# A transformer tower on one core: causal zeros and inverse roots moved to GpSimd, quantised activations kept split in SBUF

## What was changed

In the first attention the causal product is gone: after each exponential GpSimd writes zeros where the key lies behind the query, and the values wait for that (`masked`). VectorE's Newton steps for the inverse roots are gone: VectorE writes the variances, GpSimd raises them to the power -0.5 between its zeros of groups 1 and 2. The two token products of a batch become one, with a weight tensor whose other half is zero. VectorE's order changes at the end of its body. In the FFN the gate stage splits the integers once and keeps both parts of all batches in SBUF; silu and prod read them there. In silu the rounded sigmoid is written over the sigmoid. Four weights are turned in the top-k stage and no longer in the setup.

```diff
 # first attention, gpsimd
+                def causal(at, g4):
+                    for n in (2 * g4, 2 * g4 + 1):
+                        wait(pool, S["exp_ready"], at.count(PR, n + 1))
+                        pool.sem_inc(S["pool_waited"], 1)
+                        diagonal = e[:, n % 4].rearrange("p h (b q) -> p (h b) q", q=T)[:, :, 0:P]
+                        g.affine_select(out=diagonal, in_=diagonal, pattern=[[0, 4], [1, P]], base=0, channel_multiplier=-1,
+                                        compare_op=ALU.is_ge, fill=0.0).then_inc(S["masked"], 1)
...
+                def roots(n, i0, i1):
+                    wait(pool, S["var_ready"], n)
+                    c = slice(i0 * KT, i1 * KT)
+                    g.tensor_tensor(norm.y[:, c], norm.var[:, c], power[:, c], ALU.pow).then_inc(S["root_ready"], 1)
+
+                def body(at):
...
+                    if has_this:
+                        causal(at, 0)
+                        h1_copied(at)
+                        causal(at, 1)
+                    roots(at.count(1, 3), 0 if has_last else 1, 2 if has_second else 1)
+                    if has_this:
+                        causal(at, 2)
+                    if has_this:
+                        causal(at, 3)
 # first attention, tensor
-                    for kt in range(KT):
-                        ins = mm(psB[:, kt, :], featT[:, kt, :], G.tok_wT[:], start=True, stop=True)
-                    ins.then_inc(S["h0_summed"], 1)
+                    mm(flat(psB[:]), featT[:], flat(G.tok_both[:]), start=True, stop=True).then_inc(S["h0_summed"], 1)
...
-                    for h in range(4):
-
-                        ins = mm(psS[:, h, :].rearrange("p (b q) -> p b q", q=T)[:, :, 0:P],
-                                 G.identb[:], G.causal[:].unsqueeze(1).broadcast_to([P, 2, P]),
-                                 start=False, stop=True, skip_group_check=True)
-                        if h % 2 == 1:
-                            ins.then_inc(S["scored"], 1)
+                    ins.then_inc(S["scored"], 1)
 
                 def values(at, g):
-                    wait(pe, S["exp_ready"], at.count(PR, 2 * g + 2))
+                    wait(pe, S["masked"], at.count(PR, 2 * g + 2))
 # first attention, vector
+                def variances(i0, i1):
+                    c = slice(i0 * KT, i1 * KT)
+                    v.tensor_scalar(norm.var[:, c], norm.aggr[:, c, 1], EPS, None, ALU.add).then_inc(S["var_ready"], 1)
...
                     if has_next:
+                        wait(dve, S["root_ready"], at.count(1, 2))
                         norm0(nxt)
...
-                    if has_last or has_second:
-                        norm.roots(steps, v, 0 if has_last else 1, 2 if has_second else 1)
-                    if has_last:
-                        norm1(last)
+                    variances(0 if has_last else 1, 2 if has_second else 1)
                     if has_this:
                         added(this, 0)
                     if has_last:
+                        wait(dve, S["root_ready"], at.count(1, 3))
+                        norm1(last)
                         x2_largest(last)
 # products of gate, silu and prod
-            for w, x in ((w_hi, x_hi), (w_hi, x_lo), (w_lo, x_hi)):
+            for w, x in ((w_hi, x_hi), (w_lo, x_hi), (w_hi, x_lo)):
 # gate, vector
+                def low(at):
+                    wait(dve, S["hi_ready"], at.count(1, 1))
+                    v.tensor_tensor(at.columns(G.x_lo, DH * T), xi[:, at.slot], at.columns(G.x_hi, DH * T),
+                                    ALU.subtract).then_inc(S["lo_ready"], 1)
 # silu and prod, tensor
-                    wait(pe, S["lo_ready"], at.count(1, 1))
 # silu and prod, scalar
-                    if at.j is not None or at.off + 1 < NB:
-                        split_high(at.plus(1), act, a, S, G, xhl)
 # silu and prod, vector
-                    if at.j is not None or at.off + 1 < NB:
-                        split_low(at.plus(1), dve, v, S, G, xhl)
 # silu, the sigmoid's buffer
-        sq = tmp("sq", [P, 2, N], I32)
+        sq = sig[:].bitcast(I32)
```

More of the change, by code:

```diff
@@ L193, in setup_phase @@
         ffn_int = tmp("ffn_int", [P, FF * D // P], I16)
-        l1_nat = [tmp(f"l1_nat{i}", [P, DH, D]) for i in range(7)]
+        l1_nat = [tmp(f"l1_nat{i}", [P, DH, D]) for i in range(3)]
         nblk = FF * D // P // QBLK
@@ L256, in _ @@
                 sp.dma_start(G.w_score[:], w_score.partition_broadcast(P)).then_inc(small_in, 16)
+                sp.wait_ge(bias_in, 16)
+                sp.wait_ge(act_ev, 1)
+                sp.wait_ge(both_zero, 1)
+                for kt in range(KT):
+                    sp.dma_start(G.tok_both[64 * kt:64 * kt + RAW + 1, kt], G.tok_wT[:]).then_inc(both_in, 16)
                 sp.wait_ge(feats_ready, 1)
@@ L518, in attn0_phase @@
         norm = Norm(tmp, 2)
+        power = tmp("power", [P, 2 * KT])
         largest = tmp("largest", [P, NB])
@@ L566, in _, with h1_copied @@
                 pool.wait_ge(S["init"], 1)
+                g.memset(power[:], -0.5).then_inc(S["init"], 1)
+                pool.wait_ge(S["init"], 2)
                 g.memset(xv[:].rearrange("p s k h d -> p (s k h) d")[:, :, HD:HD + 1], 1.0).then_inc(S["init"], 1)
-                def body(at):
+                def causal(at, g4):
[5 more added lines that the diff above has]
+                                        compare_op=ALU.is_ge, fill=0.0).then_inc(S["masked"], 1)
+                def h1_copied(at):
                     wait(pool, S["h0_ready"], at.count(1, 1))
@@ L576, in body @@
                     g.tensor_copy(h1[:, at.slot], h0[:, at.slot]).then_inc(S["h1_begun"], 1)
-                over_batches(pool, body, 3, 1)
+                def roots(n, i0, i1):
[3 more added lines that the diff above has]
+                def body(at):
+                    has_this = at.j is not None or at.off < NB
+                    has_second = at.j is not None or at.off + 2 < NB
+                    has_last = at.j is not None or at.off > 0
+                    if has_this:
[7 more added lines that the diff above has]
+                        causal(at, 3)
+                roots(1, 1, 2)
+                roots(2, 1, 2)
+                over_batches(pool, body, 3, 2)
+                body(At(NB))
                 pool.wait_ge(S["amax_ready"], 1)
                 g.partition_all_reduce(G.scale[:, 0:1], amax[:, 0:1], P, RMAX).then_inc(S["init"], 1)
-                pool.wait_ge(S["init"], 3)
+                pool.wait_ge(S["init"], 4)
             @block.tensor
@@ L623, in scores @@
                                 r = slice(32 * h, 32 * h + 32)
-                                mm(psS[:, h, o0:o0 + T - q0], qk[r, g % 2, 0, k0:k0 + P], qk[r, g % 2, swapped, q0:T],
-                                   start=k0 == 0 and swapped == 0, stop=False, skip_group_check=True)
-                    for h in range(4):
-                        ins = mm(psS[:, h, :].rearrange("p (b q) -> p b q", q=T)[:, :, 0:P],
-                                 G.identb[:], G.causal[:].unsqueeze(1).broadcast_to([P, 2, P]),
-                                 start=False, stop=True, skip_group_check=True)
-                        if h % 2 == 1:
-                            ins.then_inc(S["scored"], 1)
+                                ins = mm(psS[:, h, o0:o0 + T - q0], qk[r, g % 2, 0, k0:k0 + P], qk[r, g % 2, swapped, q0:T],
+                                         start=k0 == 0 and swapped == 0, stop=swapped == 1, skip_group_check=True)
+                    ins.then_inc(S["scored"], 1)
                 def values(at, g):
-                    wait(pe, S["exp_ready"], at.count(PR, 2 * g + 2))
+                    wait(pe, S["masked"], at.count(PR, 2 * g + 2))
                     if g % 2 == 0:
@@ L730, in qk_copied @@
                     wait(act, S["qk_turned"], at.count(G4, g + 1))
-                    wait(act, S["scored"], at.count(PR, 2 * g - 2))
+                    wait(act, S["scored"], at.count(G4, g - 1))
                     a.copy(qk[:, g % 2], psQ[:, 0:2]).then_inc(S["qk_ready"], 1)
                 def exps(at, g):
+                    wait(act, S["scored"], at.count(G4, g + 1))
+                    wait(act, S["valued"], at.count(G4, g - 1))
                     for pr in range(2):
                         n = 2 * g + pr
-                        wait(act, S["scored"], at.count(PR, n + 1))
-                        wait(act, S["valued"], at.count(G4, g - 1))
-                        a.activation(e[:, n % 4], psS[:, 2 * pr:2 * pr + 2, 0:384], ACT.Exp,
+                        a.activation(e[:, n % 4, :, 0:384], psS[:, 2 * pr:2 * pr + 2, 0:384], ACT.Exp,
                                      scale=ATT_SCALE).then_inc(S["exp_ready"], 1)
@@ L870, in _ @@
                     norm.moments(steps, v, 1, h0[:, n])
-                    norm.roots(steps, v, 1, 2)
+                    variances(1, 2)
                     if n == 0:
```

(62 more changed lines are left out.)

46 lines of the change are left out of this document (16 added, 30 removed).

## What the kernel has to compute

```python
h = tok(x)                       # 64 x 256 ids -> 57 features -> 256 channels
h = h + attn0(layernorm(h))      # q = k = v = input, 16 heads of 16, causal softmax
h = h + ffn(layernorm(h))        # weights 4 bits by blocks, activations rounded to 16 bits
h = h + attn1(layernorm(h), ...) # top-64 keys per head
h = h + mix(layernorm(h), ...)   # sigmoid(xr Wr) * (relu(xk Wk)^2 Wv)

# attn0:  w = where(causal, q k^T / 4, lowest); softmax(w) v
# ffn:    x = act_qdq(x)                                 # one scale for the whole tensor
#         up, gate = act_qdq(x Wu^T), act_qdq(x Wg^T)
#         gate = act_qdq(gate * u16(sigmoid(gate)))
#         return act_qdq(gate * up) Wd^T
```

## Baseline

| what | us |
|---|---|
| median of 3 runs | 3528.23 |
| the profiled execution, its own time | 3528.36 |
| its span in the trace | 3526.6 |

### Profiler output for the unedited kernel

The page is one execution under the profiler, slowest core; times in us unless marked ns, Lnnn a source line. Parts: engine busy times, 40 slices in busy tenths (PEclk is TensorE's granted clock), DMA queues, the critical chain, the costliest instruction groups (busy, mean ns, idle before and its releaser), DMA issues. The chain is left out here.

```text
span 3526.6 us, 103077 instructions
## 1 busy us (share of the span) xinstructions
PE 3091.0 (88%) x37267; PEld 2439.3 (69%) x37267; DVE 2859.7 (81%) x5693; ACT 2142.3 (61%) x3298; POOL 524.4 (15%) x346
## 2 busy tenths in 40 slices
PE   1699999999799888878879999999279999999998
PEld 1466556555688777757768888888257777777776
DVE  8577777777666799978877888888779998998996
ACT  1688888888555677768864444444135555555554
POOL 1000000000000277710001111111001111111111
PEclk6799999999999999999999999999689999999999
DMA  1211111111477688878886777776123333333331
GB/s 49 70 47 48 52 47 47 47 47 46 156 253 259 248 321 321 321 270 321 322 299 209 243 244 244 244 244 235 60 100 114 107 107 107 108 113 115 110 107 57
DMA packets 191452, 569.31 MB, mean 161 GB/s; under 512 B 21793, under 2 KB 60066, under 8 KB 191394
## 3 DMA queue, kind: packets, MB, share of 16 engines
q1 hardware_dynamic: 191394, 568.55, 45.7%
HBM read 278.01 MB, written 290.46 MB: 161 GB/s over the span
## 5 line engine op out<-in xcount | busy, mean ns | idle before, releaser
L741 ACT ACTIVATE a_e<-a0ps_scores 128x768 f32<-128x768 f32 x512 | 386.6, 807 | 63.9 <-PE a0ps_scores L628 59.8
L896 PE MATMUL pps_ps<-p_xhl,w_upT_hi 128*128 128x256 f16 x1536 | 258.2, 275 | 64.2 <-DVE p_xhl L911 64.0
L896 PE MATMUL sps_ps<-s_xhl,w_upT_hi 128*128 128x256 f16 x1536 | 258.0, 274 | 58.2 <-DVE s_xhl L911 58.2
L1348 PE MATMUL dps_down<-w_downT_hi,d_ohl 128*128 128x256 f16 x1536 | 276.0, 275 | 15.1 <-DVE d_ohl L1492 15.1
L896 PE MATMUL gps<-g_xhl,w_gateT_hi 128*128 128x256 f16 x1536 | 254.8, 274 | 13.6 <-DVE g_xhl L911 13.6
L2014 DVE RECIPROCAL b_rec<-bps_sums 128x512 f32<-128x512 f32 x64 | 214.9, 3358 | 33.6 <-DVE b_x L494 25.5
L1136 POOL TENSOR_TENSOR s_gs<-s_gi,s_sq 128x1536 int32<-128x1536 int32 x64 | 221.2, 3457 | 103.3 <-DVE s_sq L1115 103.3
L643 PE MATMUL a0ps_values<-a_e,a_xv 128*32 128x256 f32 (+1 forms) x4096 | 220.8, 333 | 0.2 <-ACT a_e L741 0.2
L896 PEld LDWEIGHTS pps_ps<-p_xhl,w_upT_hi 128*128 128x128 f16 x1536 | 146.0, 98 | 98.5 <-ACT p_ui L1209 49.2
L1348 PE MATMUL dps_down<-w_downT_lo,d_ohl 128*128 128x256 f16 x768 | 211.2, 275 | 0.0
L896 PE MATMUL sps_ps<-s_xhl,w_upT_lo 128*128 128x256 f16 x768 | 210.7, 274 | 0.0
(11 more groups left out here) (276 smaller groups left out, 8353.7 us busy)
## 6 DMA issues: line engine op xcount, KB each, us to landing
gate_dram<-g_gate SPq DMA_DIRECT2D x64, 768.0 KB, 3.6
s_gate<-gate_dram SPq DMA_DIRECT2D x64, 768.0 KB, 4.9
gated_dram<-s_gs SPq DMA_DIRECT2D x64, 768.0 KB, 3.6
p_gs<-gated_dram SPq DMA_DIRECT2D x64, 768.0 KB, 5.0
prod_dram<-p_prod SPq DMA_DIRECT2D x64, 768.0 KB, 3.7
d_prod<-prod_dram SPq DMA_DIRECT2D x64, 768.0 KB, 5.8
kv_dram<-d_kv SPq DMA_DIRECT2D x64, 768.0 KB, 3.6
b_kv<-kv_dram SPq DMA_DIRECT2D x64, 768.0 KB, 4.8
```

The lines of the kernel that those rows point to most:

```text
L741: a.activation(e[:, n % 4], psS[:, 2 * pr:2 * pr + 2, 0:384], ACT.Exp, scale=ATT_SCALE).then_inc(S["exp_ready"], 1)
L896: ins = mm(out[:, t], w[:, dh, t * P:(t + 1) * P], x[:, dh, :], start=n == 0, stop=n == 3 * DH - 1)
L1348: ins = mm(psD[:, u, kt, :], ohl[:, u, part, t, cols], w[:, t, :], start=n == 0, stop=n == 3 * FT - 1)
```

## A guess before measuring

Attention was taken as bounded by a new loop, silu and prod by DMA, gate by TensorE: 3528 + 55 - 63 = 3520 us, between 3450 and 3580.

## Measured

New time over old: 1.0081, so slower.

The changed kernel takes 3557.39 us (median of 4 runs, 3555.02 to 3561.86) against 3529.07 us before (4 runs): a ratio of 1.0081, 95% interval 1.0064 to 1.0099. Its profiled execution took 3557.32 us, with a span of 3555.3 us.

The account below looks back on a forecast made before the run.

Parts of the forecast that it names:

- The loop, forecast to add 55 us: First attention: VectorE's chain, GpSimd's power, group 2's zeros and values total 13.2 us a batch, 0.85 more, +55 over 64.
- That nothing else comes with the loop: First attention: the loop, no longer TensorE, bounds the stage; +55 us over 64 batches is the only attention term.
- Silu and prod, forecast at 31 us less each: Silu and prod: waits for VectorE's low part go, DMA then limits; 0.5 us times 128 batches, -63 us together.
- 4.4 was forecast for the transfers: Silu and prod: DMA at full use needs 4.3 us for a batch's 1.57 MB; 4.4 taken, against 4.9 before.
- Gate, forecast unchanged: Gate stage: bounded by TensorE, busy 275.64 of 290 us, so its time stays.
- VectorE's saved Newton steps lie off the loop: First attention: the Newton steps VectorE no longer does are not part of the new loop.
- the way that the prediction named to 3565 us: First attention: power and selects beside VectorE take 0.7 us longer, 45 us more on the loop; slower overall had 0.38.

## Review

### Why the prediction was wrong: the loop was right, the clock and silu's next limits were missing

The prediction added 55 us for a new loop in the first attention and took off 63 us for silu and prod together: 3520 us, faster by a little. The loop came as forecast. What failed are two terms that the sum lacked: TensorE's lower clock in the attention, and in silu the limits behind the one that was removed.

**The main cause.** The change makes the kernel 0.8% slower because GpSimd, which works in order, takes the inverse roots ahead of the causal zeros of group 2. The roots wait for VectorE's chain (added values, parts, moments, variances), the zeros wait for the roots, the values of group 2 for the zeros, and the next batch's back transposes (TensorE hands the attention's sums back to VectorE by them), which start VectorE's chain, come behind those values: a loop of 13.1 us, where a batch took 12.35 us. Shown by one swap: with the roots behind the zeros of group 2, and nothing else altered, the kernel took 3435.88 us instead of 3557.39, 2.5% less than before the change. Of the attention's loss of 81 us the loop itself makes up some 49, and batches lengthened mostly by TensorE's lower clock some 34; that clock came with the loop's waits.

**The loop, forecast to add 55 us: right.** The prediction put it together from the old trace as 5.5 + 1.2 + 1.4 + 5.1 = 13.2 us. In a batch of the shorter kind the new trace has 5.92 us from the back transposes to the variances, 1.06 until the zeros start, 1.27 to the values, and 4.89 from there to the next back transposes: 13.14 us. The 22 short batches of 36 average 13.12 us: 0.77 us over 12.35, or 49 us for 64 batches.

**That nothing else comes with the loop: the step that failed first.** The attention lost 81 us, not 55. The sum took TensorE's durations from a kernel that ran at a granted clock of 1.00; in the changed attention it is 0.90. The other 14 of the 36 batches average 14.47 us at 0.82 to 0.88. Over all 36 the mean is 13.65 us, 0.53 above the short ones, 34 us for 64 batches. In the changed kernel a stretch without any matmul is followed by work at low clock (windows: us, busy us of PE, PEld, DVE, ACT, POOL, granted clock, DMA share, GB/s):

```profile
506.20:507.70 1.50, 0.00 (x0) 0.00 (x0) 1.47 (x4) 1.50 (x3) 0.34 (x1) 1.00 0.00 0
507.70:510.00 2.30, 2.26 (x28) 1.46 (x32) 1.83 (x9) 1.40 (x3) 0.00 (x0) 0.76 0.00 0
510.00:512.50 2.50, 2.13 (x27) 1.42 (x26) 0.46 (x3) 2.30 (x4) 2.26 (x4) 0.54 0.28 105
```

A level near 0.5 is 1.2 of 2.4 GHz; the scores' products of one group then take 0.82 us instead of 0.51. In these rows the slow stretch lies beside VectorE's chain and GpSimd's power, and the batch stays short. In a long batch it lies behind the values of group 2, on the loop. From those values to the next back transposes TensorE takes 4.89 us in a short batch and 5.76 in a long one, for the same 76 matmuls and busy all the time in the long one:

```profile
512.48:517.37 4.89, 4.30 (x76) 2.47 (x77) 3.74 (x7) 3.74 (x8) 3.23 (x5) 1.00 0.18 67
525.73:531.49 5.76, 5.76 (x76) 3.03 (x76) 2.74 (x5) 2.84 (x6) 3.10 (x5) 0.70 0.07 28
```

Over 37 batches this link averages 4.84 us in the short and 5.84 in the long ones, 1.0 of the 1.35 us by which the two kinds differ: about 25 of the 34 us (an estimate from these means). The rest lies in VectorE's chain (0.23 us) and the zeros (0.12 us). The Trainium skill says in "TensorE: Matmul & The Clock Gate", section "What's actually happening", that the throttled state is the default and activity releases it; this attention agrees as far as it goes, since its clock was 1.00 before, when no wait of TensorE was over 0.7 us, and 0.90 after, with waits of up to 1.87 us. That less idling of TensorE shortens batches was tried once: with 18 products that add zeros put into two of its waits the clock rose to 0.97, 10 of 37 batches were still long, the attention was 13 us shorter and the kernel took 3548.68 us, 8.7 less. How much of the 34 us would go with a clock of 1.00 throughout stays open.

**Silu and prod, forecast at 31 us less each.** Prod gave 33 us: its wait for the low part was gone and the transfers bound it, 358 GB/s at a DMA share of 0.96, as the prediction had read from 303 GB/s at 0.83. Silu gave only 10: this step was wrong in taking one limit for both stages. In silu the load is issued on SyncE behind a store that waits for GpSimd's product, and ScalarE then waited 86 of 260 us for that load. With the load issued first silu took 310 us instead of 321; then VectorE was busy 240 of 240 us and a batch took an even 4.6 us, where 4.4 was forecast for the transfers. So silu had two further limits short of the transfers, SyncE's order and VectorE's three remaining passes (two largest values and the rounded sigmoid), about 11 us of the stage each (321 to 310 us, and 310 to the 299 that the forecast comes to). The row that showed VectorE at 242.64 of 260 us before had been counted as freed by one removed pass; its window ran into prod, and between 1250 and 1500 us, in silu alone, VectorE was busy 250 of 250.

**Gate, forecast unchanged: 10 us less.** The prediction read its engine as full, but 275.64 of 290 us left a wait. Between 950 and 1150 us TensorE waited 24 times for the low part, which VectorE split off in this stage too (who waited for whom, us in total, times, longest):

```profile
PE gps L896 <- DVE g_xhl L911: 3.9, 24, 0.2
```

At each of these waits 0.43 to 0.46 us passed between the starts of two matmuls, instead of 0.11: 7.9 us in 200. In the changed kernel, over 200 us of gate at the same clock of 1.00, the longest such distance is 0.18 us, and all others are the same 0.11 to 0.12; it issued 1816 matmuls there instead of 1759. So gate lost the low part's wait as silu and prod did, which comes to about 8 of its 10 us (an estimate from these distances, for 64 batches). Whether that comes from the order of the three products, in which the low part is now used last, or from the new place of the split in VectorE's order was not tried.

**"VectorE's saved Newton steps lie off the loop": as forecast, but they matter once it is gone.** With the steps back on VectorE and no power on GpSimd the kernel took 3495.77 us, 60 us more than with the power in its better place; ScalarE then waits 64 of 500 us for the next batch's input, which may be why.

**The causal zeros on GpSimd are no loss.** With the power on GpSimd and the causal product back on TensorE the kernel took 3479.61 us, 44 us more than with the zeros on GpSimd and the power behind group 2. Part of the 44 can be that this run released the exponentials once for four heads, where the kernel before did so after each pair; its exponentials waited 62.5 us of 500 for the scores, before the change 36.6. Nor did GpSimd's work fail by its price: forecast 1.4 us for two selects, measured 1.3, and 1.2 us for the power, measured 1.0. So the way that the prediction named to 3565 us, a power and selects 0.7 us longer than priced, did not occur; that the kernel came out close to it is luck.

**In one sum:** of the 37 us between the forecast of 3520 and the measured 3557, 26 are the attention beyond its 55, 21 are silu, and gate gave 10 back; prod came within 2 us of its forecast.

### What to carry to other kernels

An engine that works in order ties together whatever stands in its program: before moving a step to an idle engine, write down what it waits for and what stands behind it there, and add up the loop around both; here one line of order was worth 121 us while the idle engine was busy half the time. The loop that made TensorE wait also took its clock here (0.90 for 1.00), so price TensorE's links by rows at the clock that the new waits will leave. Where one wait is removed from two stages, look in each for the next limit by itself (a DMA issue behind a store, an engine at 93%) before giving both the same gain.

### What the runs showed of the hardware

VectorE's copies take longer beside GpSimd's selects. The copy into the swapped parts took 285 ns before, 285 ns with the causal product back on TensorE, and 716 to 724 ns in all 37 batches of 300 to 800 us with the selects: it started at 505.96 us, in the second of two selects that ended at 506.54, and ended 0.14 us after them. A second copy, clear of the selects, stayed at 293 to 295 ns. The scaled normalisations that write the next batch's input rose from 408 to 653 ns. The Trainium skill's "SBUF — State Buffer", section "Who interferes with whom", says that copies and scalar operations of VectorE in their two-port modes and GpSimd's instructions exclude each other for a whole instruction; these rows agree with that. It cost the loop 0.4 us a batch, which the other links, each shorter than priced, made up for.

GpSimd's power took 1007 ns on 128x4 in the attention, less than the 1120 ns of the 128x2 one in the last stage. Six of the 128x2 form in the attention took 700 ns, so it is not the form that makes the other long; what does stays open.
